# Half of the shared experts computed in the routing stage, ternary weights made in the shared stage

### What is the reference?

```python
logits = flat @ router_w.T                      # flat = layernorm(x), 2048 x 512
scores = softmax(logits)
_, topk_idx = top_k(logits + router_bias, 2)
...                                             # combine: the two scores, normalized
for e in range(16):                             # routed experts, 256 units each
    out = out + combine[:, e:e+1] * ((silu(flat @ Wu[e]) * (flat @ Wg[e])) @ Wd[e])
for s in range(1):                              # shared expert, 512 units: every token
    out = out + silu(flat @ Su[s]) * (flat @ Sg[s]) @ Sd[s]
return x + out
```

```python
wg = w.astype(bfloat16).reshape(-1, 128)
scale = clip(mean(abs(wg)), 1e-8)
q = clip(round(wg / scale), -1, 1)
w_ternary = wb + ((q * scale) - wb)
```

### Which lines change?

- The shared expert of tiles 0 to 7 is computed in the routing stage, in two groups of 512 tokens, with the tokens as the moving columns; each chunk of up to 128 hidden units is one step. Its sum with the residual goes to a new scratch tensor, `x_early`.
- The tiles are normalized in the order 8 to 15, 0 to 7, and the router's matmuls of a group of four tiles stand between the transposes of the next tiles. The matmuls that give the ranks stand behind the third chunk.
- The first four chunks are multiplied on GpSimd, ahead of the scatter, the others on VectorE, after the routing chain.
- The shared stage computes tiles 8 to 15. For tiles 0 to 7 it gathers the two expert outputs and adds them, weighted, to `x_early` (two VectorE operations for each tile).
- The ternary job of `ffn0` moves to the shared stage, one block in each step of the pipeline; its transposes use the PSUM bank of the token transposes.

The core of the diff:

```diff
-        t_ps = ph.ps("ternary_ps", [P, G, P])
...
+        def copy_back(act, s):
+            r = s - 3
+            if 0 <= r < n_rows:
+                act.wait_ge(t_ps_ready, r + 1)
+                if r >= 2:
+                    act.wait_ge(stored[r % 2], 16 * (r // 2))
+                act.activation(tT[r % 2][:, :, :], t_ps[:, :, :], ACT.Copy).then_inc(tT_ready, 1)
...
+        def bank_free(pe, s):
+            if s >= 3:
+                pe.wait_ge(tT_ready, min(s - 2, n_rows))
+
+        def on_tensor(pe, s):
+            r = s - 2
+            if r == 0:
+                pe.wait_ge(consts_in, 16)
+            if 0 <= r < n_rows:
+                pe.wait_ge(tern_f_ready, r + 1)
+                bank_free(pe, s)
+                for g in range(G):
+                    mm = pe.transpose(t_ps[:, g, :], tern_f[r % 2][:, g, :], ident[:, :])
+                mm.then_inc(t_ps_ready, 1)
...
+        return TernarySteps(n_rows + 3, start_sync, start_scalar, on_sync, copy_back, on_scalar, bank_free, on_tensor, on_vector)
...
+EARLY = 8
...
+    GE = EARLY // NTB
+    CHUNKS = [(k, c * P, min(P, U - c * P)) for k in range(2) for c in range(m.chunks)]
+    NCH = len(CHUNKS)
+    NALL = GE * NCH
+    ON_POOL = 4
+    RANKS_AFTER = 2
+    DOWN_AFTER = {min(NCH * (g + 1) + 1, NALL - 1): g for g in range(GE)}
+
+    def tile_of(n):
+        return (n + EARLY) % NT
...
-        xT_hi = sb("xT_hi", [P, KD, T], F32R)
-        xT_lo = sb("xT_lo", [P, KD, T], F32R)
+        xT_hi = sb("xT_hi", [P, KD, EARLY * P], F32R)
+        xT_lo = sb("xT_lo", [P, KD, EARLY * P], F32R)
...
+        def multiply(e, i):
+            n, p = rows_of(i), i % 2
+            e.wait_ge(up_ready, i + 1)
+            if i >= 2:
+                e.wait_ge(h_lo_ready, i - 1)
+            e.tensor_tensor(h[p][0:n, :], silu[p][0:n, :], up[p][0:n, :], ALU.mult).then_inc(h_ready, 1)
+
+        def low_part(e, i):
+            n = rows_of(i)
+            e.wait_ge(h_hi_ready, i + 1)
+            if i == ON_POOL:
+                e.wait_ge(h_lo_ready, i)
+            e.tensor_tensor(hT_lo(i)[0:n, :], h[i % 2][0:n, :], hT_hi(i)[0:n, :].bitcast(F32), ALU.subtract).then_inc(h_lo_ready, 1)
...
+            for t in range(EARLY):
+                sp.wait_ge(out_ready, t + 1)
+                sp.dma_start(x_early[t * P:(t + 1) * P, :], out[t % 2][:, :]).then_inc(early_stored[t % 2], 16)
+                if t + 2 < EARLY:
+                    sp.dma_start(x_again[t % 2][:, :], x_in[(t + 2) * P:(t + 3) * P, :]).then_inc(x_again_in[t % 2], 16)
...
+            for i in range(ON_POOL):
+                if i > 0:
+                    low_part(pool, i - 1)
+                multiply(pool, i)
+            low_part(pool, ON_POOL - 1)
...
+            def high_part(i):
+                n = rows_of(i)
+                act.wait_ge(h_ready, i + 1)
+                if i >= 8:
+                    act.wait_ge(down_ready, NTB * ((i - 8) // NCH + 1))
+                act.activation(hT_hi(i)[0:n, :], h[i % 2][0:n, :], ACT.Copy).then_inc(h_hi_ready, 1)
+
+            for i in range(NALL):
+                n, p = rows_of(i), i % 2
+                act.wait_ge(gate_ready, i + 1)
+                if i >= 2:
+                    act.wait_ge(h_ready, i - 1)
+                act.activation(silu[p][0:n, :], gate_ps[0:n, :], ACT.Silu).then_inc(silu_ready, 1)
+                if i > 0:
+                    high_part(i - 1)
+                act.wait_ge(up_ps_ready, i + 1)
+                act.activation(up[p][0:n, :], up_ps[0:n, :], ACT.Copy).then_inc(up_ready, 1)
+            high_part(NALL - 1)
...
+            def router(gi):
+                first_slot = gi % GE * S
+                pe.wait_ge(xT_ready, NTB * (gi + 1))
+                if gi >= 2:
+                    pe.wait_ge(logT_ready, gi - 1)
+                todo = [(w[:, c, :], u[:, c, first_slot:first_slot + S]) for c in range(KD) for w, u in three_passes(r_hi, r_lo, xT_hi, xT_lo)]
                 for n, (w, u) in enumerate(todo):
-                    mm = pe.matmul(y_ps[g][0:E, :], w, u, start=n == 0, stop=n == len(todo) - 1)
+                    mm = pe.matmul(log_ps[gi % 2][0:E, :], w, u, start=n == 0, stop=n == len(todo) - 1)
                 mm.then_inc(log_ps_ready, 1)
+
+            for n in range(NT):
+                pe.wait_ge(xn_ready, n + 1)
+                if n >= 2:
+                    pe.wait_ge(xT_ready, n - 1)
+                for c in range(KD):
+                    mm = pe.transpose(x_ps[n % 2][:, c * P:(c + 1) * P], xn[n % 2][:, c * P:(c + 1) * P], ident[:, :])
+                mm.then_inc(x_ps_ready, 1)
+                if n == NTB + 1:
+                    pe.wait_ge(r_ready, 2)
+                if n >= NTB and n % NTB == 1:
+                    router(n // NTB - 1)
+            router(TG - 1)
...
+            def shared_up(i):
+                g = i // NCH
+                k, c0, n = CHUNKS[i % NCH]
+                cols = slice(g * S, (g + 1) * S)
+                if i < NCH:
+                    pe.wait_ge(w_split, 2 * (3 * k + 2))
+                for part, (out_ps, freed, done) in enumerate(((gate_ps, silu_ready, gate_ready), (up_ps, up_ready, up_ps_ready))):
+                    if i > 0:
+                        pe.wait_ge(freed, i)
+                    units = slice(part * U + c0, part * U + c0 + n)
+                    todo = [(w[:, k, c, units], u[:, c, cols]) for c in range(KD)
+                            for w, u in three_passes(shared.up_hi, shared.up_lo, xT_hi, xT_lo)]
+                    for q, (w, u) in enumerate(todo):
+                        mm = pe.matmul(out_ps[0:n, :], w, u, start=q == 0, stop=q == len(todo) - 1)
+                    mm.then_inc(done, 1)
+
+            def shared_down(t):
+                g = t // NTB
+                cols = slice(t % NTB * P, t % NTB * P + P)
+                if t % NTB == 0:
+                    pe.wait_ge(h_lo_ready, NCH * (g + 1))
+                    pe.wait_ge(w_split, 2 * len(pieces))
+                if t >= 4:
+                    pe.wait_ge(out_ready, t - 3)
+                todo = []
+                for c, (k, c0, n) in enumerate(CHUNKS):
+                    i = NCH * g + c
+                    todo += [(u[0:n, cols], w[0:n, k, c0 // P, :])
+                             for u, w in three_passes(hT_hi(i), hT_lo(i), shared.dn_hi, shared.dn_lo)]
+                for q, (u, w) in enumerate(todo):
+                    mm = pe.matmul(y_ps[t % 4][:, :], u, w, start=q == 0, stop=q == len(todo) - 1)
+                mm.then_inc(down_ready, 1)
+
+            for i in range(NALL):
+                shared_up(i)
+                if i == RANKS_AFTER:
+                    pe.wait_ge(ones_set, 1)
+                    pe.wait_ge(chosen_ready, 1)
+                    pe.matmul(pre_ps, before[:, :], chosen[:, :, :], start=True, stop=True)
+                    pe.matmul(tot_ps, all_ones[:, :], chosen[:, :, :], start=True, stop=True).then_inc(ranks_ready, 1)
+                if i in DOWN_AFTER:
+                    g = DOWN_AFTER[i]
+                    for t in range(NTB * g, NTB * (g + 1)):
+                        shared_down(t)
...
+            def early_out(t):
+                p = t % 2
+                dve.wait_ge(down_ready, t + 1)
+                dve.wait_ge(x_again_in[p], 16 * (t // 2 + 1))
+                if t >= 2:
+                    dve.wait_ge(early_stored[p], 16 * (t // 2))
+                dve.tensor_tensor(out[p][:, :], y_ps[t % 4][:, :], x_again[p][:, :], ALU.add).then_inc(out_ready, 1)
+
+            for i in range(ON_POOL, NALL):
+                if i > ON_POOL:
+                    low_part(dve, i - 1)
+                multiply(dve, i)
+                if i == NALL - 1:
+                    low_part(dve, i)
+                if i in DOWN_AFTER:
+                    g = DOWN_AFTER[i]
+                    for t in range(NTB * g, NTB * (g + 1)):
+                        early_out(t)
...
+        job = last_job(ph, sb("ternary_space", [P, 8, D]), x_ps) if last_job else None
...
+            for t in range(LATE):
+                if t >= 2:
+                    pool.wait_ge(early_ready, t - 1)
+                for k in range(2):
+                    pool.indirect_dma_start(early_y[t % 2][:, k, :], None, y_dram, bass.IndirectOffsetOnAxis(ap=slots[:, t, k:k + 1], axis=0)).then_inc(early_gathered[t % 2], 16)
                 if t >= 4:
                     pool.wait_ge(out_ready, t - 3)
                 for k in range(2):
-                    pool.indirect_dma_start(y[t % 4][:, k, :], None, y_dram, bass.IndirectOffsetOnAxis(ap=slots[:, t, k:k + 1], axis=0)).then_inc(gathered[t % 4], 16)
+                    pool.indirect_dma_start(y[t % 4][:, k, :], None, y_dram, bass.IndirectOffsetOnAxis(ap=slots[:, EARLY + t, k:k + 1], axis=0)).then_inc(gathered[t % 4], 16)
...
+                if job:
+                    if st.live(1):
+                        pe.wait_ge(xT_lo_ready, st.item(1) + 1)
+                    job.tensor(pe, st.base)
```

(148 more changed lines are left out.)

159 lines of the change are left out of this document (107 added, 52 removed).

### Where does the old version spend its time?

One profiled execution on the slowest core, in us unless ns is written; L12 is line 12 of the kernel. 1 busy time (PEld: TensorE's weight loads), 2 busy tenths in 40 slices (PEclk: granted clock), 3 DMA queues, 4 the chain that ended last, 5 costly groups with the idle time before them and its releaser, 6 DMA issues. The chain is left out here.

```text
span 3006.9 us, 43828 instructions
## 1 busy us (share of the span) xinstructions
PE 2249.1 (75%) x12528; PEld 1622.2 (54%) x12528; DVE 1868.2 (62%) x3279; ACT 1223.0 (41%) x1732; POOL 1058.6 (35%) x945
## 2 busy tenths in 40 slices
PE   5748999965888641599989956499794941799899
PEld 4623333344555320588879945354373720688798
DVE  5447888745888766588843347655336553677544
ACT  2216777723222211587831113244431210688621
POOL 1133333331000044599941101122226034788711
PEclk9858999987999855799999977699997955899999
DMA  4453222155444343444323222443255140566433
GB/s 138 126 178 120 65 65 64 46 170 193 123 126 126 110 141 61 140 133 152 110 100 106 91 96 87 114 99 98 67 170 183 39 169 1 175 206 200 167 125 101
DMA packets 285983, 359.40 MB, mean 120 GB/s; under 512 B 87992, under 2 KB 169176, under 8 KB 282024
## 3 DMA queue, kind: packets, MB, share of 16 engines
q1 hardware_dynamic: 204712, 267.16, 28.4%
q0 software_dynamic: 27392, 64.55, 6.7%
q10 hardware_dynamic: 53760, 26.22, 2.9%
HBM read 360.83 MB, written 113.91 MB: 158 GB/s over the span
## 5 line engine op out<-in xcount | busy, mean ns | idle before, releaser
L1020 DVE TENSOR_REDUCE attn_neg_max<-attn_s_ps 128x1 f32<-128x512 f32 x512 | 323.3, 683 | 91.8 <-PE attn_s_ps L964 91.4
L927 ACT ACTIVATE attn_probs<-attn_st_ps 128x1024 f32<-128x1024 f32 x256 | 254.3, 1024 | 153.8 <-PE attn_st_ps L945 152.9
L964 PE MATMUL attn_s_ps<-attn_k_st,attn_q_st 48*128 48x512 f32 x512 | 204.4, 479 | 57.8 <-DMA attn_k_st<-kT_parts 35.9
L2512 DVE TENSOR_TENSOR ffn0experts_up_lo<-ffn0experts_up_raw,ffn0experts_up_hi 128x1408 fp32r<-128x1408 f32 x80 | 190.0, 2375 | 40.2 <-ACT ffn0experts_up_hi L2408 40.2
L964 PEld LDWEIGHTS attn_s_ps<-attn_k_st,attn_q_st 48*128 48x128 f32 x512 | 90.8, 196 | 223.6 <-DVE attn_neg_max L1020 172.8
L2512 DVE TENSOR_TENSOR ffn1experts_up_lo<-ffn1experts_up_raw,ffn1experts_up_hi 128x1024 fp32r<-128x1024 f32 x96 | 142.5, 1485 | 85.2 <-ACT ffn1experts_up_hi L2408 85.2
L2401 POOL TENSOR_TENSOR ffn0experts_dn_lo<-ffn0experts_dn_raw,ffn0experts_dn_hi 128x1536 fp32r<-128x1536 f32 x40 | 186.6, 4664 | 19.2 <-ACT ffn0experts_dn_hi L2441 17.3
L1249 DVE CUSTOM_DVE_ANT_0 attn_masked<-attn_s_ps,attn_mask 128x128 f32<-128x128 f32 (+3 forms) x256 | 115.6, 487 | 91.5 <-PE attn_s_ps L1185 89.0
L945 PE MATMUL attn_st_ps<-attn_q_st,attn_k_st 50*128 50x512 f32 x512 | 157.3, 456 | 7.1 <-DMA attn_q_st<-attn_max_lo 6.1
L400 POOL TENSOR_TENSOR qkv_q_cos<-qkv_qkv,qkv_cos 128x640 f32<-128x640 f32 x32 | 52.2, 1631 | 298.3 <-ACT qkv_qkv L347 298.3
L2401 POOL TENSOR_TENSOR ffn1experts_dn_lo<-ffn1experts_dn_raw,ffn1experts_dn_hi 128x1024 fp32r<-128x1024 f32 x48 | 135.9, 2832 | 33.9 <-ACT ffn1experts_dn_hi L2441 33.9
(11 more groups left out here) (507 smaller groups left out, 6885.8 us busy)
## 6 DMA issues: line engine op xcount, KB each, us to landing
ffn0experts_up_raw<-in_w_up SPq DMA_DIRECT2D x40, 1408.0 KB
ffn1experts_up_raw<-in_w_up SPq DMA_DIRECT2D x48, 1024.0 KB
ffn0experts_dn_raw<-in_w_down SPq DMA_DIRECT2D x40, 768.0 KB
ffn1experts_dn_raw<-in_w_down SPq DMA_DIRECT2D x48, 512.0 KB
qT_parts<-qkv_qT_hi ACTq DMA_DIRECT2D x48, 256.0 KB
attn_q_st<-qT_parts SPq DMA_DIRECT2D x128, 96.0 KB
attn_q_st<-qT_parts SPq DMA_DIRECT2D x48, 256.0 KB, 3.6
ffn_y<-ffn1experts_y SPq DMA_DIRECT2D x48, 256.0 KB, 3.4
```

Source lines behind the costliest of these rows:

```text
L927: act.activation(probs[g][:, :, :], st_ps[g % 2][:, :, :], ACT.Exp, scale=scale).then_inc(exp_ready, 1)
L964: pe.matmul(s1_ps[BANK[g]][:, :], q_st[p][half, hp, qt * P:(qt + 1) * P], k_st[p][half, :], start=True, stop=True).then_inc(s1_ready, 1)
L1020: dve.tensor_reduce(neg_max[p % 2][:, col:col + 1], s1_ps[BANK[g]][:, :], AX.X, ALU.max, negate=True).then_inc(s1_read, 1)
L2512: dve.tensor_tensor(lo[:, chunks, :], raw[:, chunks, :], hi[:, chunks, :].bitcast(F32), ALU.subtract).then_inc(up_lo_ready, 1)
```

### How fast was the old version?

| | us |
|---|---|
| kernel before, median of 3 runs | 3034.46 |
| the profiled execution | 3008.88 |
| its span | 3006.9 |
| TensorE busy, share of the span | 2249.1 (75%) |
| VectorE busy | 1868.2 (62%) |
| ScalarE busy | 1223.0 (41%) |
| GpSimd busy | 1058.6 (35%) |
| mean granted TensorE clock | 0.873 |

### Faster or slower?

The edit saved 3.4% of the run time.

| | before | changed |
|---|---|---|
| median, us | 3035.11 (4 runs, 3031.86 to 3044.1) | 2932.17 (4 runs, 2923.67 to 2947.67) |
| profiled execution, its span, us | 3008.88, 3006.9 | 2929.16, 2927.5 |
| mean granted TensorE clock | 0.873 | 0.886 |

The ratio is 0.9662, 95% interval 0.9616 to 0.9708: 103 us less by the medians, where 145 us were forecast. The kernel is faster, but the time lies outside the forecast range of 2860 to 2918 us.

What follows compares the result with a forecast made beforehand. Both shared stages were taken as bound by TensorE at full clock, with TensorE nearly idle in routing. Shared tiles removed, routing ffn1, routing ffn0, shared ffn0, shared ffn1: -175 + 3 + 10 + 15 + 2 = -145 us, so 2889 us, range 2860 to 2918.

Steps and rivals of the forecast that it cites:

- The two shared stages were called TensorE's: Shared stages of ffn0 and ffn1: bound by TensorE at full clock; eight tiles fewer in each save 100 and 75 us.
- The step that failed: ffn0's shared stage: ternary block and early sum bring VectorE to 11 us, under TensorE's 12.5 per tile; only 15 us show.
- the filling was to cost 8 us and the last blocks 3: ffn0's shared stage: filling steps show as 8 us and the last blocks as 3, beside transposes of 0.5 us a step.
- Routing of `ffn0`, 10 us lost: ffn0 routing: 99 us of early matmuls, about 5 slow-clock start and 5 tail replace some 95; 5 won at router.
- Routing of `ffn1`, 3 us lost by a later scatter: ffn1 routing: early matmuls fit into 81 us; scatter starts some 8 us later, router matmuls give back about 5.
- The rival: Routing stages: clock stays at 0.50 to 0.52, early matmuls cost 99 and 66 us more; about 3044 us; slower: 3%.

### Why was the prediction wrong?

The direction held, and two of the four stages came within 2 us of the forecast, a third within 5; the size failed in one stage, which missed by 43 us of a total miss of 45 (the four stages changed by -99.8 us in place of -145).

- **The two shared stages were called TensorE's, and eight tiles fewer were to save 100 and 75 us.** In `ffn1` that holds: the stage fell from 160.4 to 86.5 us, with 9.36 us a tile before and 9.37 after.
- **The step that failed: in `ffn0`'s shared stage a ternary block and an early sum were to hide under TensorE's 12.5 us a tile, and only 15 us (transposes, filling, last blocks) were to show.** The stage fell by 42.3 us, not 85. Its steps took 20.7 us, not the 13.0 (12.5 and 0.5 for transposes) of the forecast. The work does fit, as the engine sum had it; the order did not. SyncE issues the load of the next ternary block only behind its wait for the finished tile; it lands 5.3 us later; ScalarE, which takes its instructions in order, stands at that block's cast (up to 14 us a step) with the copies that TensorE and VectorE need behind it. TensorE then pauses for 5.2 us of a step and works at a granted clock of 0.50 for 4.4 us behind the pause, where it had 1.00 ahead of it; that costs about 2.2 us more. That late load is the main cause of the outcome: with nothing but this load issued one step earlier the steps fell to 13.3 us, the stage from 174 to 136 us, and the kernel from 2939.1 to 2899.9 us on one chip. Making VectorE's ternary block shorter instead (five of its operations on a quarter of the columns) left the steps at 20.8 us. The Trainium skill says the same of ScalarE, in "PSUM — Partial Sum Buffer", section "Engine vs sequencer instructions": its queue is a strict FIFO. The trace agrees: all four ScalarE operations began within 1.6 us behind the load. The forecast summed each engine's work and never followed the load through two in-order queues.
- **In the same stage the filling was to cost 8 us and the last blocks 3.** From the first transpose to the first output it grew from 26.4 to 39.8 us (13.4), of which 4.1 went away with the earlier load and 5.3 with VectorE's shorter block, each alone; the stretch behind the last output grew from 3.8 to 8.1 us (4.3). Fill and tail together missed by 7 us, the steps by 36 (from 186.6 us for fifteen to 126.6 for seven, 60 less where 96 were forecast).
- **Routing of `ffn0`, 10 us lost.** Measured 8.5. The sum had 5 us for a slow clock at the start of the early matmuls and 5 for the end of the stage. The first matmuls stood 0.43 us apart for 3.6 us, then 0.23, which cost under 2 us; from the last matmul to the next stage it was 4.0. The other terms of this stage were not measured one by one, so the close total does not show each of them right.
- **Routing of `ffn1`, 3 us lost by a later scatter.** The first scatter came 3.7 us later in the stage, near the forecast, but the stage grew by 7.9, to 150.3 us. The other 4 us were not in the sum. Before, the next stage began 9.4 us behind the start of the last scatter; now it began 12.9 us behind it, and 6.0 us behind the issue of the last 256 KB store. The loads and stores of the early outputs run beside the scatter and land in 8.2 and 7.0 us (medians). Four buffers for loads and stores, on top of the earlier ternary load, gave 149.8 us, against 154.1 us with that load alone on the same chip, one trace each; 143 had been expected, so buffers alone don't explain the growth, and the rest is open.
- **The rival: the early tiles' matmuls run at the half clock of the routing stages, 3044 us.** It did not come. In `ffn1` TensorE was busy for 37 of 37 us and then 35 of 45 behind the logits, at a granted clock of 0.95 and 0.94, so at the high level of 2.4 GHz for most of it, where it had been 0.52. In `ffn0` it was busy for 47 of 47 us and then 58 of 63, at 0.96 and 0.97.

### What carries over to other kernels?

A budget of each engine's work for a step says that it can fit, not that it does. When a second job is woven into a pipeline, follow each of its loads: behind which wait is it issued, how long until it lands, and what stands behind its first reader in that engine's order. A load for the next step belongs ahead of the step's waits. Count the pause of TensorE with the slow matmuls behind it: 5.2 us of waiting cost 7.4 us a step here. And a stage that ends in stores needs their landing time in the sum, taken from a stretch with the same traffic.

### What was not expected of the hardware?

Transfers of 256 KB got slow in the routing stage, beside the scatter. The 256 KB stores of expert outputs land in 3.4 us (median, kernel before), the 256 KB stores of the early outputs in 7.0 us (8.5 in a second trace of the changed kernel, and up to 12.7 for one store in the kernels with the earlier load). In the kernel with four buffers the DMA engines were busy for 0.95 of ten microseconds of this and moved 136 GB/s; the scatter alone had left them at 0.02, and the expert stage of `ffn1` moves 184 GB/s at 0.56. No run kept these loads and stores and left the scatter out, so that the scatter slows them is likely, not shown.

VectorE's small operations were stretched by GpSimd. Timelines of VectorE and GpSimd in `ffn1`'s routing chain of the changed kernel:

```profile
2487.59 0.42 DVE L2382 TENSOR_REDUCE ffn1route_tiles_of<-ffn1route_over 128x16 f32<-128x256 f32 x1
2488.05 0.94 DVE L2383 TENSOR_TENSOR ffn1route_pairs<-ffn1route_lower,ffn1route_tiles_of 128x256 f32<-128x256 f32 x1
...
2490.15 1.15 DVE L2387 TENSOR_TENSOR ffn1route_slot<-ffn1route_slot,ffn1route_shift 128x256 f32<-128x256 f32 x1
...
2493.45 1.39 DVE L2395 TENSOR_TENSOR ffn1route_cmp_b<-ffn1route_chosen,ffn1route_cmp_a 128x256 f32<-128x256 f32 x1
```

```profile
2487.43 1.29 POOL L2125 TENSOR_TENSOR ffn1route_x<-ffn1route_h,ffn1route_x 128x512 fp32r<-128x512 f32 x1 [2.89 <-ACT ffn1route_x L2201]
2489.72 1.29 POOL L2118 TENSOR_TENSOR ffn1route_h<-ffn1route_silu,ffn1route_up 128x512 f32<-128x512 f32 x1 [1.01 <-ACT ffn1route_up L2212]
2493.05 1.51 POOL L2125 TENSOR_TENSOR ffn1route_x<-ffn1route_h,ffn1route_x 128x512 fp32r<-128x512 f32 x1 [2.04 <-ACT ffn1route_x L2201]
```

Three VectorE operations with two inputs took 0.94, 1.15 and 1.39 us while a GpSimd operation ran, and ended 0.27 to 0.29 us behind the end of that one; in the kernel before, the same three took 0.42 us each. The reduction at 2487.59, with one input, took 0.42 us beside the same GpSimd operation. The Trainium skill, "SBUF — State Buffer", section "SBUF: two separate sides", states an exclusive lock on the port pair that both share, held for a whole instruction; on VectorE's side it names, among others, operations with two inputs in SBUF, against a GpSimd operation that reads SBUF. These rows agree with that. The first two stand ahead of the slots that the scatter waits for, and cost 1.25 us there (0.52 + 0.73), a part of its 3.7 us.
